# Graph attention: TensorE sums a tile's 49 weighted slots ahead of, not behind, the next tile's gathered half

## The chip, the cores and the metric

The kernel runs on 1 core of one Trainium2 chip. The metric is the device time of one execution in microseconds (us). TensorE (PE) multiplies matrices, VectorE (DVE) and ScalarE (ACT) work element by element, GpSimd (POOL) issues the indirect DMAs (gathers by index), and SyncE (SP) issues the plain ones. Each engine runs its own instruction stream in order and waits for the others through semaphores.

## The reference, cut to what matters

Four graph layers run one after the other on 3125 nodes with 64 features and 103125 edges sorted by destination. The first of them holds two attention convolutions; only these are touched by the change:

```python
def _gatv2_conv(x, src, dst, Wl, bl, Wr, br, att, bias, Hh, Cc):
    xl = (x @ Wl + bl).reshape(N, Hh, Cc)
    xr = (x @ Wr + br).reshape(N, Hh, Cc)
    e = jax.nn.leaky_relu(xl[s] + xr[d], NEG_SLOPE)
    logits = jnp.einsum('ehc,hc->eh', e, att)
    m = jax.ops.segment_max(logits, d, num_segments=N)
    a = jnp.exp(logits - m[d])
    denom = jax.ops.segment_sum(a, d, num_segments=N)
    a = a / (denom[d] + 1e-16)
    out = jax.ops.segment_sum(xl[s] * a[:, :, None], d, num_segments=N)
    return out.reshape(N, Hh * Cc) + bias
```

Here s and d are the sources and destinations with self loops added. Layer 1 has 12 heads of 12 channels, layer 2 has 1 head of 64 channels. ("Layer" means one of these two from here on.)

## The kernel before

`attend` does one attention layer. It is called twice, for layer 1 and for layer 2. The destination nodes are cut into 25 tiles of 128 (0 to 24), one node to a partition. A node's incoming edges lie in slots along the free axis: 24 slots whose source rows TensorE picks by one-hot matrices, 24 slots whose source rows GpSimd gathers with one indirect DMA for each slot, and one slot of the node's own. That makes NS = 49. A row is wd = 156 numbers wide in layer 1 and 65 in layer 2. Nodes with more edges have them in extra blocks of 8 slots; only the first tiles have such blocks. Slots beyond a tile's need are gathered in groups of four or blanked.

The engines work on different tiles at once, with two buffers (b = 0, 1) for the gathered rows G, the slots z and the sum's PSUM bank. For each tile t:

- GpSimd fetches the own rows of tile t+1 (L1692) once `own_free` says that VectorE is done with that buffer (VectorE's step for the own slot of tile t-1, L1897 and L1899), and then gathers tile t's rows (L1717, 16 to 24 DMAs). Extra blocks come behind them (L1700).
- TensorE, in its step t (L1786), does the sums of extra blocks of tile t-1, then `add_picked(t+1)`: the picked half of the next tile, 8 groups in layer 1 and 4 in layer 2, each the own row (L1744) plus the one-hot products (L1771). Then `add_gathered(t+1)`: 8 or 4 groups, each the own row (L1744) plus the gathered rows (L1756). It waits first until all gathers of tile t+1 have landed. Groups go through four PSUM banks in turn. Last comes the sum of tile t (L1795): 49 float32 matmuls with the identity that add the weighted slots of z into one bank, once `wgt_ready` says that VectorE has weighted them (L1919).
- ScalarE, for each tile, takes the exponential of the logits (L1949) and then copies the 16 or 8 groups of tile t+1 from PSUM into z (L1937). That copying waits until the sum of tile t-1 has been made, since it writes the same buffer of z.
- VectorE, for each tile t, prepares tile t+1's one-hot matrices and own row (L1823 to L1830), scores the picked slots (L1892) and the own slot (L1897), waits until ScalarE has copied all gathered groups of tile t, scores these (L1902), reduces to logits (L1904 to L1909), takes over and divides the sum of tile t-1 (`finish`, L1873 to L1882, waits for that sum), and after the exponential weights the slots (L1917, L1919).

No queue is planned by costs; the order within each engine is the order of the code, and the loops are rolled (two tiles to a turn, the last by itself).

```python
            def tile(t, b, i, last):
                extras(pe, prev, nx, sum_extra)
                pe.reg_mov(prev, extra_of(pe, g, t))
                if not last:
                    add_picked(t + 1, 1 - b)
                    add_gathered(t + 1, 1 - b, i + b)
                wait_count(pe, wgt_ready, t + 1, g["pe_turns"])
```

Of the kernel before, what the change touches and what calls it, by code (L numbers as in the profile page):

```python
# [74 lines left out]
def wait_count(eng, sem, count, turns):  # L75


    eng.wait_ge(sem, count)
    eng.sem_inc(turns, 1)
# [39 lines left out]
def bank(g, i):  # L119

    return g["banks"][:, i, :]
# [1415 lines left out]
def extra_of(eng, g, t):  # L1537

    return eng.value_load(g["info"][0:1, 6, bass.ds(t, 1)], min_val=0, max_val=SB * U)


def list_halves(eng, g, t):

    return eng.value_load(g["info"][0:1, 7, bass.ds(t, 1)], min_val=1, max_val=LB // LH)
# [8 lines left out]
def attend(nc, g, heads, chans, att, bias, left, both, thirds, result):  # L1553
# [8 lines left out]
    with ExitStack() as ctx:  # L1562
# [42 lines left out]
        def tiles(eng, tile):  # L1605

            with eng.Fori(0, T // 2) as i:
                tile(2 * i, 0, i, False)
                tile(2 * i + 1, 1, i, False)
            tile(T - 1, 0, T // 2, True)  # L1610

        def extras(eng, prev, n, body):

            blocks = eng.snap(prev, min_val=0, max_val=SB * U)
            with eng.If(blocks > 0):
                with eng.Fori(0, blocks) as e:
                    body(e, eng.snap(n, min_val=0, max_val=SB * U))
                    eng.reg_add(n, n, 1)
            with eng.Else():
                eng.sem_inc(g[turns_of[eng]], 1)  # L1620
# [3 lines left out]
        def counters(eng, name, turns):  # L1624

            turns_of[eng] = turns
            prev, n = eng.alloc_register(f"{name}_prev_{s.id}"), eng.alloc_register(f"{name}_extra_{s.id}")
            eng.reg_mov(prev, 0)
            eng.reg_mov(n, 0)
            return prev, n  # L1630
# [101 lines left out]
        @block.tensor  # L1732
        def _(pe):
            prev, nx = counters(pe, "pe", "pe_turns")

            gathered = [pe.alloc_register(f"pe_gathered{b}_{s.id}") for b in range(2)]
            for b in range(2):
                pe.reg_mov(gathered[b], 0)

            def own_first(out, b):  # L1740

                for third in range(3):
                    row = own_thirds[:, b, third, :].unsqueeze(1).to_broadcast([P, gw, wd])
                    pe.matmul(out, g["ident_b"][:, :], row, start=(third == 0), stop=False, skip_group_check=True)  # L1744

            def add_gathered(t, b, i):

                pe.reg_add(gathered[b], gathered[b], list_halves(pe, g, t) * (LH * 16))
                wait_count(pe, g_in[b], pe.snap(gathered[b], min_val=1, max_val=T * LB * 16), g["pe_turns"])
                wait_count(pe, blank[b], i * (2 * (LB // LH - 1)) + 2 * (LB // LH - 1), g["pe_turns"])  # L1750
                pe.sem_inc(gi_free[b], 1)
                for k in range(nl):
                    wait_count(pe, z_copied, t * (ng + nl) + ng + k + 1, g["pe_turns"])
                    out = bank(g, k % ZB)[:, 0:gw * wd]
                    own_first(out, b)
                    mm = pe.matmul(out, g["ident"][:, :], G[:, b, k * gw:(k + 1) * gw, :].rearrange("p k w -> p (k w)"),  # L1756
                                   start=False, stop=True, skip_group_check=True)
                    mm.then_inc(z_ready, 1)

            def add_picked(t, b):  # L1760

                wait_count(pe, own_split, t + 1, g["pe_turns"])
                wait_count(pe, pick_ready, t + 1, g["pe_turns"])
                for k in range(ng):
                    wait_count(pe, z_copied, t * (ng + nl) + k + 1, g["pe_turns"])
                    out = bank(g, k % ZB)[:, 0:gw * wd]
                    own_first(out, b)
                    for c in range(gw):
                        at = k * gw + c
                        for third in range(3):  # L1770
                            mm = pe.matmul(out[:, c * wd:(c + 1) * wd], pick[:, b, at * P:(at + 1) * P],  # L1771
                                           thirds[:, at, third, :], start=False, stop=(c == gw - 1 and third == 2),
                                           skip_group_check=True)
                    mm.then_inc(z_ready, 1)

            def sum_extra(e, n):

                wait_count(pe, x_wgt, n + 1, g["pe_turns"])
                for c in range(B):
                    mm = pe.matmul(bank(g, 6)[:, 0:wd], g["ident"][:, :], GX[:, c, :], start=(c == 0), stop=(c == B - 1))  # L1780
                mm.then_inc(x_sum, 1)

            add_picked(0, 0)
            add_gathered(0, 0, 0)

            def tile(t, b, i, last):  # L1786
                extras(pe, prev, nx, sum_extra)
                pe.reg_mov(prev, extra_of(pe, g, t))
                if not last:
                    add_picked(t + 1, 1 - b)  # L1790
                    add_gathered(t + 1, 1 - b, i + b)
                wait_count(pe, wgt_ready, t + 1, g["pe_turns"])
                wait_count(pe, num_taken, t + 1, g["pe_turns"])
                for k in range(NS):
                    mm = pe.matmul(bank(g, 4 + b)[:, 0:wd], g["ident"][:, :], z[:, b, k, :], start=(k == 0),  # L1795
                                   stop=(k == NS - 1))
                mm.then_inc(sum_ready, 1)
            tiles(pe, tile)
            extras(pe, prev, nx, sum_extra)

# [699 lines left out]
```

## Time and profile before

| | |
|---|---|
| time, median of 3 runs | 6391.77 us (6391.4 to 6391.79) |
| the profiled execution | 6387.43 us, span 6385.3 us |
| busy in the span | PE 2251.2 us (35%), DVE 2946.7 us (46%), ACT 965.2 us (15%), POOL 3477.2 us (54%) |
| mean granted TensorE clock | 0.780 of full speed |
| layer 1 (`attend`) | from about 2247 to 3480 us |
| layer 2 (`attend`) | from about 3599 to 4520 us |

The two calls of `attend` take about a third of the span. No engine is busy all the time in them, so the busy shares say little. The timeline says more: a row gives the start of an instruction (or of a run of equal ones), its duration, and in brackets how long the engine had been idle and which event ended that.

### The profile page before, as it was taken

To read this page: it belongs to the slowest core of one execution; us is meant where nothing else is said; L and a number is where in the kernel's file an instruction comes from. 1 tells how busy PE (TensorE), PEld (TensorE's weight loads), DVE (VectorE), ACT (ScalarE), POOL (GpSimd) and SP (SyncE) were. 2 spreads that over 40 slices of the span, in tenths; PEclk is the share of its full clock that TensorE was granted. 3 is DMA by queue.
4 is the path that set the end of the run, shared out by engine and by line. 5 is a ranking of instruction groups with operands and counts; after the bars stand their busy time and mean duration, and the time that the engine had idled before them with its cause. 6 is when DMAs were issued, how large, how long until landed. Compare 5 with 4: busy or idle time off the path is not lost. (4 is left out here: it accounts for less than half of the span.)

```text
span 6385.3 us, 82908 instructions
## 1 busy us (share of the span) xinstructions
PE 2251.2 (35%) x19219; PEld 1733.9 (27%) x19220; DVE 2946.7 (46%) x4993; ACT 965.2 (15%) x1397; POOL 3477.2 (54%) x3335
## 2 busy tenths in 40 slices
PE   2001212210000646777786456677496300000001
PEld 1001112110000424655565245556482100000000
DVE  9315677764534545756675233444344322222221
ACT  0201112210058011221221101111004100000000
POOL 0365777677720057657553367766100277777774
PEclk9999999999955668988898577888698755555555
DMA  9320000000068433222221233322309432222221
GB/s 412 116 30 11 5 5 6 6 4 3 5 212 307 165 64 65 61 57 59 55 55 31 48 38 46 49 47 46 136 2 367 166 50 51 54 53 53 49 50 35
DMA packets 360018, 490.75 MB, mean 77 GB/s; under 512 B 242303, under 2 KB 266112, under 8 KB 359936
## 3 DMA queue, kind: packets, MB, share of 16 engines
q0 software_dynamic: 118064, 135.36, 13.1%
q1 hardware_dynamic: 225072, 271.66, 12.7%
q10 hardware_dynamic: 16800, 82.74, 3.1%
q8 instruction: 38, 0.62, 0.0%
q14 instruction: 44, 0.36, 0.0%
HBM read 367.05 MB, written 122.44 MB: 77 GB/s over the span
## 5 line engine op out<-in xcount | busy, mean ns | idle before, releaser
L1717 POOL DMA_INDIRECT gathered<-TAB,gat_idx x1000 | 1190.1, 1190 | 319.0 <-issue 302.2
L874 POOL DMA_INDIRECT PAIR<-pair,pair_at x876 | 963.3, 1100 | 339.5 <-issue 339.2
L2214 POOL DMA_INDIRECT e_rows<-FEATURES,e_idx x876 | 840.9, 960 | 274.7 <-issue 266.3
L1744 PE MATMUL banks<-own_thirds,ident_b 128*128 128x468 bf16 (+1 forms) x1800 | 483.7, 381 | 572.6 <-DMA gathered<-TAB,gat_idx 506.6
L1795 PEld LDWEIGHTS banks<-at_z,ident 128*128 128x128 f32 x4900 | 616.6, 194 | 37.5 <-issue 30.9
L1795 PE MATMUL banks<-at_z,ident 128*128 128x156 f32 (+1 forms) x4900 | 617.0, 289 | 20.8 <-DVEq L1921 20.8
L2322 DVE TENSOR_TENSOR e_z<-e_rows,e_attr 128x512 f32 x116 | 80.3, 692 | 928.2 <-DMA e_rows<-FEATURES,e_idx 849.1
L802 PE MATMUL banks<-differs,ident_b 128*128 128x32 bf16 (+6 forms) x3642 | 191.9, 221 | 843.6 <-DVEq L746 843.6
L1937 ACT COPY at_z<-banks 128x468 f32<-128x468 f32 (+1 forms) x600 | 309.5, 528 | 1131.6 <-PE banks L1756 822.2
L2393 PE MATMUL banks<-ident,oxt 128*64 128x128 f32 x25 | 6.7, 419 | 1324.2 <-ACT oxt L2381 1324.2
L802 PEld LDWEIGHTS banks<-differs,ident_b 128*128 128x128 bf16 x3642 | 183.5, 119 | 849.2 <-issue 849.2
L1902 DVE SCALAR_TENSOR_TENSOR at_zt<-at_z,arow 128x3600 f32<-128x3600 f32 (+1 forms) x50 | 143.5, 2870 | 543.7 <-ACT at_z L1937 543.7
L1744 PEld LDWEIGHTS banks<-own_thirds,ident_b 128*128 128x128 bf16 x1800 | 172.0, 104 | 794.5 <-issue 741.4
L2393 PEld LDWEIGHTS banks<-ident,oxt 128*64 128x64 f32 x25 | 3.3, 156 | 1325.5 <-issue 1324.4
L1692 POOL DMA_INDIRECT own<-TAB,nidc x50 | 49.5, 989 | 523.4 <-DVEq L1899 258.1
L1756 PE MATMUL banks<-gathered,ident 128*128 128x468 f32 (+1 forms) x600 | 314.2, 609 | 0.0
L1307 PE MATMUL banks<-cv_parts,A 128*128 128x192 bf16 x1875 | 175.3, 253 | 367.3 <-DVEq L1155 367.3
L2237 POOL DMA_INDIRECT e_rows<-FEATURES,nid_i x4 | 3.8, 941 | 501.0 <-PEq L2149 500.0
L1904 DVE TENSOR_REDUCE lg<-at_zt 128x588 f32<-128x7056 f32 (+1 forms) x50 | 273.1, 5462 | 1.7
L1307 PEld LDWEIGHTS banks<-cv_parts,A 128*128 128x128 bf16 x1875 | 160.0, 101 | 374.6 <-DVEq L1155 371.1
L1771 PE MATMUL banks<-thirds,at_pick 128*128 128x156 bf16 (+1 forms) x3600 | 233.9, 214 | 0.0
L1771 PEld LDWEIGHTS banks<-thirds,at_pick 128*128 128x128 bf16 x3600 | 210.0, 99 | 57.8 <-issue 4.4
(408 smaller groups left out, 4530.5 us busy)
## 6 DMA issues: line engine op xcount, KB each, us to landing
PAIR<-fill ACTq DMA_DIRECT2D x25, 3200.0 KB, 34.7
rows<-PAIR SPq DMA_DIRECT2D x100, 800.0 KB
prow<-PAIR SPq DMA_DIRECT2D x25, 3200.0 KB
at_codes<-CODES SPq DMA_DIRECT2D x50, 768.0 KB
KEPT<-A SPq DMA_DIRECT2D x25, 800.0 KB, 14.6
A<-KEPT SPq DMA_DIRECT2D x25, 800.0 KB, 22.1
gathered<-TAB,gat_idx POOLq DMA_INDIRECT x1000
PAIR<-pair,pair_at POOLq DMA_INDIRECT x876
```

The lines of the kernel that those rows point to most:

```text
L802: pe.matmul(out[:, 0:upto(k)], g["ident_b"][:, :], differs[:, 0:upto(k), k], start=False, stop=False, skip_group_check=True)
L874: pool.indirect_dma_start(g["PAIR"], at, pair[:, k, c, :], None, bounds_check=OFF - 1, oob_is_err=False).then_inc(rest_out if j else first ...
L1307: mm = pe.matmul(summed(n, 2)[:, j, :], A[:, src, d * P:(d + 1) * P], third(l, src).rearrange("p i f -> p (i f)"), start=(src == 0), stop= ...
L1717: pool.indirect_dma_start(G[:, b, c, :], None, left, at).then_inc(g_in[b], 16)
L1744: pe.matmul(out, g["ident_b"][:, :], row, start=(third == 0), stop=False, skip_group_check=True)
L1756: mm = pe.matmul(out, g["ident"][:, :], G[:, b, k * gw:(k + 1) * gw, :].rearrange("p k w -> p (k w)"), start=False, stop=True, skip_group_ ...
L1771: mm = pe.matmul(out[:, c * wd:(c + 1) * wd], pick[:, b, at * P:(at + 1) * P], thirds[:, at, third, :], start=False, stop=(c == gw - 1 and ...
L1795: mm = pe.matmul(bank(g, 4 + b)[:, 0:wd], g["ident"][:, :], z[:, b, k, :], start=(k == 0), stop=(k == NS - 1))
L1902: st.after(dve.scalar_tensor_tensor(out=zt[:, LS:NS, :], in0=zb[:, LS:NS, 0:hc], scalar=0.0, in1=free_bcast(arow[:, :], NS - LS, 0), op0=A ...
L1904: st.after(dve.tensor_reduce(lg[:, :, :], by_head(zt[:, :, :]), AX.X, ALU.add))
L1937: act.copy(z[:, b, k * gw:(k + 1) * gw, :].rearrange("p k w -> p (k w)"), bank(g, k % ZB)[:, 0:gw * wd]).then_inc(z_copied, 1)
L2214: pool.indirect_dma_start(G[:, k, c, :], None, table, at).then_inc(g_in[q], 16)
```

## The change

In TensorE's step for tile t the gathered half of tile t+1 moves from ahead of the sum of tile t to behind it. No instruction is added or removed; the other engines' streams are as before.

```diff
                 if not last:
                     add_picked(t + 1, 1 - b)
-                    add_gathered(t + 1, 1 - b, i + b)
                 wait_count(pe, wgt_ready, t + 1, g["pe_turns"])
                 wait_count(pe, num_taken, t + 1, g["pe_turns"])
                 for k in range(NS):
                     mm = pe.matmul(bank(g, 4 + b)[:, 0:wd], g["ident"][:, :], z[:, b, k, :], start=(k == 0),
                                    stop=(k == NS - 1))
                 mm.then_inc(sum_ready, 1)
+                if not last:
+                    add_gathered(t + 1, 1 - b, i + b)
             tiles(pe, tile)
```

## Rows read from the trace of the kernel before

**Rows 1.** Timeline, layer 1: start, duration, engine, line, operation, count, [idle before <-releaser]
```profile
2839.52 3.91 DVE L1902 SCALAR_TENSOR_TENSOR at_zt<-at_z,arow 128x3600 f32<-128x3600 f32 x1 [22.73 <-ACT at_z L1937]
...
2862.09 3.90 DVE L1919 TENSOR_TENSOR at_z<-at_z 128x3600 f32<-128x3600 f32 x1
...
2862.09 0.76 PE L1744 MATMUL banks<-own_thirds,ident_b 128*128 128x468 bf16 x3
...
2873.12 13.15 PE L1795 MATMUL banks<-at_z,ident 128*128 128x156 f32 x98
...
2873.97 0.95 POOL L1692 DMA_INDIRECT own<-TAB,nidc  x1 [22.81 <-DVEq L1899]
...
2874.19 3.91 DVE L1902 SCALAR_TENSOR_TENSOR at_zt<-at_z,arow 128x3600 f32<-128x3600 f32 x1 [1.10 <-ACT at_z L1937]
...
2896.42 3.90 DVE L1919 TENSOR_TENSOR at_z<-at_z 128x3600 f32<-128x3600 f32 x1
...
2930.41 13.15 PE L1795 MATMUL banks<-at_z,ident 128*128 128x156 f32 x98
...
2931.49 3.91 DVE L1902 SCALAR_TENSOR_TENSOR at_zt<-at_z,arow 128x3600 f32<-128x3600 f32 x1 [23.49 <-ACT at_z L1937]
```

**Rows 2.** Timeline, layer 1: VectorE in its first and last tiles
```profile
2321.01 3.90 DVE L1919 TENSOR_TENSOR at_z<-at_z 128x3600 f32<-128x3600 f32 x1
...
2336.64 3.91 DVE L1902 SCALAR_TENSOR_TENSOR at_zt<-at_z,arow 128x3600 f32<-128x3600 f32 x1 [4.41 <-ACT at_z L1937]
...
2472.94 3.90 DVE L1919 TENSOR_TENSOR at_z<-at_z 128x3600 f32<-128x3600 f32 x1
...
2487.34 3.91 DVE L1902 SCALAR_TENSOR_TENSOR at_zt<-at_z,arow 128x3600 f32<-128x3600 f32 x1 [3.18 <-ACT at_z L1937]
...
2522.83 3.90 DVE L1919 TENSOR_TENSOR at_z<-at_z 128x3600 f32<-128x3600 f32 x1
...
2553.74 3.91 DVE L1902 SCALAR_TENSOR_TENSOR at_zt<-at_z,arow 128x3600 f32<-128x3600 f32 x1 [19.33 <-ACT at_z L1937]
...
3435.15 3.91 DVE L1902 SCALAR_TENSOR_TENSOR at_zt<-at_z,arow 128x3600 f32<-128x3600 f32 x1 [3.22 <-ACT at_z L1937]
```

**Rows 3.** Timeline, layer 1: the sum of its last tile
```profile
3457.03 3.90 DVE L1919 TENSOR_TENSOR at_z<-at_z 128x3600 f32<-128x3600 f32 x1
...
3461.28 15.04 PE L1795 MATMUL banks<-at_z,ident 128*128 128x156 f32 x98 [14.06 <-DVEq L1921]
```

**Rows 4.** Timeline, layer 2: one tile
```profile
3907.55 1.13 PE L1744 MATMUL banks<-own_thirds,ident_b 128*128 128x390 bf16 x3 [12.57 <-DMA gathered<-TAB,gat_idx]
...
3914.43 11.05 PE L1795 MATMUL banks<-at_z,ident 128*128 128x65 f32 x98
...
3915.43 1.83 DVE L1902 SCALAR_TENSOR_TENSOR at_zt<-at_z,arow 128x1600 f32<-128x1600 f32 x1 [11.03 <-ACT at_z L1937]
...
3925.62 0.23 DVE L1873 COPY num<-banks 128x65 f32<-128x65 f32 x1 [3.81 <-PE banks L1795]
...
3930.59 1.82 DVE L1919 TENSOR_TENSOR at_z<-at_z 128x1600 f32<-128x1600 f32 x1
```

**Rows 5.** Timeline, layer 2: tiles 4 and 24
```profile
3844.50 1.83 DVE L1902 SCALAR_TENSOR_TENSOR at_zt<-at_z,arow 128x1600 f32<-128x1600 f32 x1 [12.57 <-ACT at_z L1937]
...
4472.80 0.67 PE L1744 MATMUL banks<-own_thirds,ident_b 128*128 128x390 bf16 x3 [0.96 <-ACT at_z L1937]
...
4478.46 1.82 DVE L1902 SCALAR_TENSOR_TENSOR at_zt<-at_z,arow 128x1600 f32<-128x1600 f32 x1 [1.92 <-ACT at_z L1937]
```

**Rows 6.** Timeline, layer 2: TensorE after short idle times; last tile's sum
```profile
4298.76 1.14 PE L1744 MATMUL banks<-own_thirds,ident_b 128*128 128x390 bf16 x3 [4.31 <-DMA gathered<-TAB,gat_idx]
...
4420.47 0.94 PE L1744 MATMUL banks<-own_thirds,ident_b 128*128 128x390 bf16 x3 [2.81 <-DMA gathered<-TAB,gat_idx]
...
4495.28 14.96 PE L1795 MATMUL banks<-at_z,ident 128*128 128x65 f32 x69 [6.78 <-DVEq L1921]
```

**Rows 7.** Layer 2, last sum: window, us, busy PE PEld DVE ACT POOL, granted clock, DMA
```profile
4495.30:4516.30 21.00, 21.00 (x98) 20.93 (x98) 0.00 (x0) 0.00 (x0) 0.00 (x0) 0.50 0.00 1
```

## Prediction

> **What bounds the kernel now.** I read the timeline of both `attend` calls engine by engine, since the page's busy shares are averages over four graph layers. Two instants of each tile t carry the argument: the start of L1902, when VectorE has tile t's gathered slots, and the end of L1919, when tile t's weights are ready for the sum.
>
> In layer 1 [rows 1] two tiles take 2931.49 - 2839.52 = 91.97 us, 46.0 each. Inside:
>
> - L1902 to the end of L1919 is 2865.99 - 2839.52 = 26.5 us for tile 10 and 2900.32 - 2874.19 = 26.1 for tile 11. I use 26.3.
> - Tile 10's weights are ready at 2865.99, but its sum starts at 2873.12, behind tile 11's gathered half. Tile 11's are ready at 2900.32, but its sum starts at 2930.41, 30.1 us later: TensorE stands waiting for tile 12's gathers, with the sum queued behind them.
> - The gathered half takes 12.1 us from its first matmul (2862.09) to L1902 (2874.19), ScalarE's copies in it. The sum takes 13.15.
> - GpSimd's row L1692 waited 22.81 us for VectorE's L1899, the step after the own slot of tile 11, and went on at 2873.97. The gathers of tile 12 come behind it and VectorE gets them at 2931.49. So the loop that sets the pace is gathers, gathered half, VectorE, permission for the gathers two tiles on. The sum is not in it: VectorE is scoring the next tile while TensorE sums.
>
> Layer 2 [rows 4] is similar but shorter: L1902 to the end of L1919 takes 3932.41 - 3915.43 = 17.0 us, of which 3.81 is VectorE waiting in L1873 for the sum of the tile before. TensorE had waited 12.57 us for gathers ahead of this.
>
> **The change part by part.** No instruction is added, no DMA is moved; GpSimd's and SyncE's streams are untouched. What moves is one wait. The sum's wait for the weights of tile t now stands ahead of the gathered half of t+1. Queued behind it on TensorE are that half and everything later. ScalarE waits for it to copy, VectorE waits for the copies, and SyncE's list load waits for `gi_free`, which the gathered half gives; that load is two tiles ahead and stays covered.
>
> This closes a new loop: weights of t, sum of t, gathered half of t+1, L1902 of t+1, weights of t+1. No second buffer opens it. The old order had the sum beside VectorE's scoring; that cover is gone.
>
> *Layer 1, steady tiles.* 26.3 + 0.4 (in the last tile the weights were ready at 3460.86 and the sum began at 3461.28 [rows 3]) + 13.15 + 12.1 = 52.0 us per tile. The gathers now land ahead of it: from GpSimd's permission (2873.97) to the gathered half took at most 2931.49 - 12.1 - 2873.97 = 45.4 us [rows 1], and permission for tile t+1 comes about 7 us (2873.09 - 2865.99) after the weights of t-1, while the sum of t ends 52 + 13.6 us after these. That leaves 13 us of slack. The first four picked groups of t+2 follow the gathered half at once, the other four wait for ScalarE, which first does the exponential. They end before the weights, by how much the trace doesn't show; I estimate 2 to 3 us.
>
> Is the clock up when the sum starts? An idle time of 4.31 us and more is followed by a first group at 1.13 to 1.14 us, the half-clock duration; after 2.81 us it was 0.94, between this and 0.67 [rows 5, 6]. So a gap of 2 to 3 us is a toss-up. Started after 14.06 us of idling, layer 1's sum took 15.04 instead of 13.15 [rows 3, 1]: the clock came back during it. I add 0.5 of the 1.9: 52.5 us per tile, bounds 52.0 and 53.9.
>
> From tile 4 to tile 24 before took 3435.15 - 2553.74 = 881.4 us [rows 2]. Now 20 x 52.5 = 1050: +168.6 (bounds +158.6, +196.6).
>
> *Layer 1, tiles 0 to 3* [rows 2]. Weights of tile 0 are ready at 2324.91; + 0.4 + 13.2 + 12.1 = 2350.6 for L1902 of tile 1 instead of 2336.64, +14.0. Tile 2 waits for gathers behind extra blocks that themselves wait for VectorE, so I let it carry 14.0 and add none. Weights of tile 2 come at 2476.84 + 14.0; + 25.7 = 2516.5 against 2487.34, +29.2. Weights of tile 3 at 2526.73 + 29.2; + 25.7 = 2581.6 against 2553.74, +27.9. Layer 1: +28 + 169 = +197.
>
> *Layer 2, steady tiles.* Here the clock decides. After the gathered half TensorE does all four picked groups of t+2 (a bank each, nothing to wait for), ends about 3.4 us after L1902 and idles until the weights, some 10 us on. That is longer than the idle times that ended at half clock. The trace has one sum of this layer that began after such a gap, in the last tile: after 6.78 us of idling it ran its 98 matmuls (each of the 49 shows as two) in 21.0 us, at a granted clock of 0.50 to the end, which is the 1.2 GHz level of 1.2 and 2.4 [rows 6, 7]. The same 98 take 11.05 when they follow the gathered half directly [rows 4]. Thus now every sum would take 21.1. The gathered half behind it starts at half clock too: 3915.43 - 3907.55 = 7.9 us to L1902 instead of 4478.46 - 4472.80 = 5.7 [rows 4, 5]. VectorE's part loses its wait: 17.0 - 3.81 + 0.4 = 13.5 us. Loop: 13.5 + 0.4 + 21.1 + 0.1 + 7.9 = 43.0 us per tile. Bounds: 40.8 if the gathered half finds the full clock, 44.8 if it stays low throughout (5.7 by the ratio of a first group's 1.13 to 0.67 is 9.7, an estimate from these rows).
>
> Before, tile 4 to tile 24 took 4478.46 - 3844.50 = 634.0 us, 31.7 each [rows 5]. Now 20 x 43.0 = 860: +226 (bounds +182, +262). Tiles 0 to 3 wait for gathers and extra blocks longer than a sum: +2 (bounds 0 and +20, two more slow sums on the path). At the end, VectorE's last tile no longer waits for a sum, -3.4. Layer 2: +225.
>
> A rule speaks against this slow sum. The Trainium skill ("TensorE: Matmul & The Clock Gate", Part 1: The HAM clock gate) says that once sustained work has raised the clock, whatever follows runs at 2.4 GHz. Layer 1's last sum does that; layer 2's last sum, equally unbroken but of 65 columns, doesn't. By the rule the total would be that of the second rival; by the row it is the sum below.
>
> *Total.* +197 + 225 = +422 on the profiled execution's 6387.4 us (2 us more than its span) gives 6809; the median of the runs is 4 us above that execution. I say 6810.
>
> **The rivals.**
>
> 1. *Both loops close, layer 2 at half clock* (above). Own range: low 6387 + 187 + 179 = 6753, high 6387 + 225 + 279 = 6891. For it: each link is a wait in the code, and both clock cases have a row. Against: only one sum of layer 2 shows the half clock. Chance 0.80.
> 2. *Loops close, but layer 2's sums regain the full clock.* At layer 1's loss of 1.9 us (11.05 + 1.9 = 13.0): 13.5 + 0.4 + 13.0 + 0.1 + 5.7 = 32.7 us per tile, 20 x 32.7 = 654, +20. Total 6387 + 197 + 20 = 6604. If they never lose it: 30.8 us, below the 31.7 of before, which the gathers set; +0, total 6584. For it: layer 1's row, and the skill's rule. Against: the 21.0 us of [rows 7]. Chance 0.13.
> 3. *Faster: the sum fits into the wait for gathers.* Tile 11's sum has 30.1 us of waiting to hide in and needs 13.2 [rows 1]. If that held for all tiles, sums would be free, and a gathered half that follows one would begin at full clock, 2.2 us earlier (7.9 - 5.7). In 25 tiles of layer 2 and every second of layer 1, 37 x 2.2 = 81: 6306. It decides wherever weights are ready 13.2 us before the next gathers land. Against: tile 10 misses this now (weights at 2865.99, while tile 11's half began at 2862.09), and once one tile misses it, the next weights come 26.3 us after L1902 while its gathers have long landed. Chance 0.04.
> 4. *Nothing moves*: the wait changes place but gathers still end last in every tile. Needs the same condition as 3, without the clock's gain. Chance 0.01. Some mixture of 1 and 2 has the remaining 0.02.
>
> **How the numbers follow.** The predicted time is rival 1's, 6810. Leaving out 2 to 4 drops 0.2, so the range is that of 1, widened on the low side for sums that are slow only in part: 6690 to 6890. A measurement of this kernel tells about 0.2% (13 us) from no change. Slower by more than that: 1, 2 and the mixture, 0.95. Faster: 0.04. Within: 0.01.
>
> **What would show it.** In the changed kernel's profile: L1902 rows 52 to 54 us apart in layer 1 and about 43 in layer 2; sums that start 0.4 us after L1919 and wait for L1921 in nearly every tile; L1744's wait for the gathers nearly gone; GpSimd's L1692 waiting longer for L1899; L1873's wait for the sum gone; L1795 with 65 columns near 215 ns instead of 113 (21.0 and 11.05 us over 98), granted clock 0.50 under it. The prediction is wrong if layer 2's sums run at full clock (then about 6600), or if L1902 follows something other than the sum and the gathered half.

## The result and the profile after

| | before | after |
|---|---|---|
| median | 6391.78 us (4 runs, 6391.4 to 6393.22) | 6792.76 us (4 runs, 6788.11 to 6794.53) |
| ratio | 1 | 1.0626, 95% interval 1.0607 to 1.0644 |
| the profiled execution | 6387.43 us, span 6385.3 | 6794.53 us, span 6792.4 |
| mean granted TensorE clock | 0.780 | 0.633 |

The kernel is 401 us slower. The mean clock says little of the change: it lay between 0.656 and 0.781 in executions of the kernel before that took the same time, and from 200 to 1760 us, ahead of both layers, it was 1.00 in the execution profiled before and 0.50 in the one after. VectorE's and ScalarE's lines after TensorE's edit are one higher than before (L1902 is now L1903, L1919 is L1920, L1921 is L1922), the sum is L1794.

The groups of instructions, matmuls of the sum in both layers: busy us and mean ns of one, idle us ahead of them and what ended it. First the kernel before:

```profile
L1795 PE MATMUL banks<-at_z,ident 128*128 128x156 f32 x2450 | 330.6, 297 | 14.1 <-DVEq L1921 14.1
...
L1795 PE MATMUL banks<-at_z,ident 128*128 128x65 f32 x2450 | 286.4, 280 | 6.8 <-DVEq L1921 6.8
```

and the changed kernel:

```profile
L1794 PE MATMUL banks<-at_z,ident 128*128 128x65 f32 x2450 | 515.3, 410 | 232.0 <-DVEq L1922 232.0
L1794 PE MATMUL banks<-at_z,ident 128*128 128x156 f32 x2450 | 345.1, 305 | 78.2 <-DVEq L1922 78.2
```

(Neighbouring matmuls overlap in the profile, so the mean of one times their number is more than the busy time.) The same 2450 matmuls of 65 columns keep TensorE busy for 515.3 us instead of 286.4, those of 156 columns for 345.1 instead of 330.6. The weights now end TensorE's idle time ahead of the sum, 310.2 us in all instead of 20.9.

Layer 1, one tile of the timeline after; it answers to [rows 1]:

```profile
2895.47 3.91 DVE L1903 SCALAR_TENSOR_TENSOR at_zt<-at_z,arow 128x3600 f32<-128x3600 f32 x1 [17.85 <-ACT at_z L1938]
...
2913.07 1.33 PE L1744 MATMUL banks<-own_thirds,ident_b 128*128 128x468 bf16 x3 [13.67 <-ACT at_z L1938]
...
2918.01 3.90 DVE L1920 TENSOR_TENSOR at_z<-at_z 128x3600 f32<-128x3600 f32 x1
...
2922.27 13.22 PE L1794 MATMUL banks<-at_z,ident 128*128 128x156 f32 x98 [2.30 <-DVEq L1922]
...
2947.44 3.95 DVE L1903 SCALAR_TENSOR_TENSOR at_zt<-at_z,arow 128x3600 f32<-128x3600 f32 x1 [18.42 <-ACT at_z L1938]
```

The chain reads straight down: weights at 2921.91, sum at 2922.27, 13.22 us, the gathered half, L1903 at 2947.44. That is 52.0 us from one L1903 to the next. TensorE waits for no gathers in it; between the fourth and the fifth picked group it waits 13.67 us for ScalarE, ends the picked half 2.30 us ahead of the weights, and the sum starts at full clock.

Layer 2, one tile; it answers to [rows 4]:

```profile
4297.32 1.83 DVE L1903 SCALAR_TENSOR_TENSOR at_zt<-at_z,arow 128x1600 f32<-128x1600 f32 x1 [21.23 <-ACT at_z L1938]
...
4304.12 0.23 DVE L1874 COPY num<-banks 128x65 f32<-128x65 f32 x1 [0.42 <-DVE lg L1910]
...
4309.08 1.82 DVE L1920 TENSOR_TENSOR at_z<-at_z 128x1600 f32<-128x1600 f32 x1
...
4311.26 19.00 PE L1794 MATMUL banks<-at_z,ident 128*128 128x65 f32 x88 [10.44 <-DVEq L1922]
...
4332.19 1.18 PE L1744 MATMUL banks<-own_thirds,ident_b 128*128 128x390 bf16 x3
...
4340.20 1.83 DVE L1903 SCALAR_TENSOR_TENSOR at_zt<-at_z,arow 128x1600 f32<-128x1600 f32 x1 [23.01 <-ACT at_z L1938]
```

The busy time by engine in windows over the end of that sum and the gathered half (window, us, PE, PEld, DVE, ACT, POOL, granted clock, DMA share, GB/s):

```profile
4319.00:4332.00 13.00, 13.00 (x63) 13.00 (x63) 0.00 (x0) 0.00 (x0) 9.65 (x12) 0.50 0.16 28
4332.00:4336.00 4.00, 4.00 (x11) 2.26 (x11) 0.00 (x0) 0.48 (x1) 3.08 (x4) 0.50 0.14 27
4336.00:4340.00 4.00, 4.00 (x25) 2.09 (x24) 0.00 (x0) 1.46 (x3) 3.08 (x4) 0.88 0.23 29
```

TensorE idles 10.44 us, then the sum runs at half clock to its end, and the gathered half brings the clock back after some 4 us. VectorE's wait for the sum (3.81 us in [rows 4]) is gone; the 0.42 us ahead of its L1874 are for its own L1910.

Tiles 1 and 3 of layer 2 differ from the rest: their sums came after a short idle time and were slow all the same. The sum of tile 1, and two windows within it (same columns as above):

```profile
3925.84 19.72 PE L1794 MATMUL banks<-at_z,ident 128*128 128x65 f32 x98 [1.78 <-DVEq L1922]
```

```profile
3925.90:3927.30 1.40, 1.40 (x13) 1.40 (x14) 0.00 (x0) 0.00 (x0) 1.09 (x2) 1.00 0.95 391
3927.50:3945.50 18.00, 18.00 (x86) 18.00 (x86) 4.13 (x8) 0.00 (x0) 13.72 (x15) 0.50 0.32 26
```

It began at full clock after 1.78 us of idling, fell to half within 2 us and stayed there. Tile 3's did the same after 1.60 us (19.4 us); tile 2's, after 1.11 us, kept the full clock (11.1 us).

### The profile page after: what moved, and what is told of

It reads as the page before. It is cut to its first block and busy times, and to the rows that moved or that the text cites. A ratio compares the mean times of both kernels' runs of the same rounds, so it can differ in the third digit from the quotient of the medians.

```text
span 6792.4 us, 82908 instructions
## 1 busy us (share of the span) xinstructions
PE 2499.1 (37%) x19219; PEld 1982.4 (29%) x19220; DVE 2944.7 (43%) x4993; ACT 959.8 (14%) x1397; POOL 3359.1 (49%) x3335
## 5 line engine op out<-in xcount | busy, mean ns | idle before, releaser
L1717 POOL DMA_INDIRECT gathered<-TAB,gat_idx x1000 | 1074.7, 1075 | 342.3 <-issue 303.6
L1794 PE MATMUL banks<-at_z,ident 128*128 128x156 f32 (+1 forms) x4900 | 860.4, 357 | 310.3 <-DVEq L1922 310.3
L1794 PEld LDWEIGHTS banks<-at_z,ident 128*128 128x128 f32 x4900 | 851.4, 261 | 318.0 <-issue 318.0
L1903 DVE SCALAR_TENSOR_TENSOR at_zt<-at_z,arow 128x3600 f32<-128x3600 f32 (+1 forms) x50 | 143.6, 2872 | 1029.5 <-ACT at_z L1938 1029.5
L1756 PE MATMUL banks<-gathered,ident 128*128 128x468 f32 (+1 forms) x600 | 292.8, 572 | 0.0
L1905 DVE TENSOR_REDUCE lg<-at_zt 128x588 f32<-128x7056 f32 (+1 forms) x50 | 273.1, 5462 | 1.7
L1771 PE MATMUL banks<-thirds,at_pick 128*128 128x156 bf16 (+1 forms) x3600 | 253.2, 223 | 0.0
L1771 PEld LDWEIGHTS banks<-thirds,at_pick 128*128 128x128 bf16 x3600 | 228.3, 103 | 69.0 <-issue 23.8
```

What stands on the lines that cost most here:

```text
L1717: pool.indirect_dma_start(G[:, b, c, :], None, left, at).then_inc(g_in[b], 16)
L1903: st.after(dve.scalar_tensor_tensor(out=zt[:, LS:NS, :], in0=zb[:, LS:NS, 0:hc], scalar=0.0, in1=free_bcast(arow[:, :], NS - LS, 0), op0=A ...
L1905: st.after(dve.tensor_reduce(lg[:, :, :], by_head(zt[:, :, :]), AX.X, ALU.add))
```

## The experiments

Each kernel was timed beside the kernel before on the same chip, and ratios are to that. The kernel before took 6382.19 us beside l1_only, l2_only, after_half and filled, 6388.36 beside before_half, odd_first, before_own_mid and after_own_mid, and 6390.28 beside filled62, wide and own_mid_list. "Changed kernel" is the kernel after.

### One layer at a time

The edit of the changed kernel for l2_only; l1_only has `heads > 1` in both places:

```diff
                 if not last:
                     add_picked(t + 1, 1 - b)
+                    if not (heads == 1):
+                        add_gathered(t + 1, 1 - b, i + b)
...
-                if not last:
+                if not last and (heads == 1):
                     add_gathered(t + 1, 1 - b, i + b)
```

> The new order in layer 1 only. Theory: +194 us, by the shift of L1902 of tile 24 in the two traces, so 6586 us. Rival (the cost lies in the clock, thus in layer 2 alone): 6392 to 6420 us.

> The new order in layer 2 only. Theory: +206 us, so 6598 us; the two layers' costs add up to that of the whole change. Rival (layer 2 is bound by the gathers, the sum hides): 6392 us.

l1_only: 6580.53 us, ratio 1.0315 (1.0298 to 1.0332), +198 us on 6382.19. l2_only: 6587.15 us, ratio 1.0324 (1.0307 to 1.0342), +205 us. The two add up to 403, the whole change is 401: two separate losses of nearly equal size, within 5 us of the increments expected (+194 and +206).

### Half a sum, in either order

The sum leaves out 24 of the 49 slots, so the output is another one; only the time is of use. The edit is the same in the changed kernel (after_half) and in the kernel before (before_half):

```diff
-                for k in range(NS):
-                    mm = pe.matmul(bank(g, 4 + b)[:, 0:wd], g["ident"][:, :], z[:, b, k, :], start=(k == 0),
+                for k in range(NS // 2, NS):
+                    mm = pe.matmul(bank(g, 4 + b)[:, 0:wd], g["ident"][:, :], z[:, b, k, :], start=(k == NS // 2),
```

> The changed kernel, but the sum leaves out slots 0 to 23 and adds 25 of 49. Theory (the sum is in the loop): 24 x 0.268 us less per tile in layer 1, 10.3 less in layer 2 until gathers bind; about 150 and 200 us less, 6440 us. Rival (the sum is beside the path and something else is the loop): 6793 us.

> The kernel before, but the sum leaves out slots 0 to 23 and adds 25 of 49. Theory (the sum is hidden behind VectorE's scoring in the old order): within 20 us of 6392 us. Rival (any TensorE work costs its length): 6.4 us per tile of layer 1 and 5.4 of layer 2 less, about 6100 us.

after_half: 6437.99 us, ratio 1.0087 (1.007 to 1.0104); it is 56 us slower than the kernel before and the changed kernel 401, so about 345 us less. before_half: 6351.8 us, ratio 0.9942 (0.9925 to 0.9959), 37 us less, more than the 20 expected: a miss. The same 24 slots per tile are worth nine times as much in the new order. In the old one the sum is not wholly off the path: L1902 of layer 2's tile 24 came at 4453.72 us instead of 4478.46 [rows 5], while that of layer 1 came at 3440.99 instead of 3435.15 [rows 2]. So it was worth something in layer 2, where VectorE waits 3.81 us for it [rows 4]: with half the sum VectorE's part, L1902 to the end of L1919, is 13.3 to 13.6 us instead of 16.7 to 17.0. Another 10 us come from layer 2's last sum, which nothing covers (10.9 instead of 21.1 us).

### The clock in layer 2

Idle-time matmuls between the picked half and the wait for the weights (filled62 has 62 of them):

```diff
                     add_picked(t + 1, 1 - b)
+                    if heads == 1:
+                        for _ in range(50):
+                            row = own_thirds[:, 1 - b, 0, :].unsqueeze(1).to_broadcast([P, gw, wd])
+                            pe.matmul(bank(g, 7)[:, 0:gw * wd], g["ident_b"][:, :], row, start=True, stop=True,
+                                      skip_group_check=True)
```

> The changed kernel with 50 idle-time matmuls (bf16, 390 columns, into an unused bank, their result unread) between the picked half and the wait for the weights, in layer 2 only. Theory (loop plus clock): the sum of 65 columns starts at full clock and takes 11 us instead of 21, the gathered half 5.7 instead of about 7; the loop of layer 2 falls from 41.8 to 31 us per tile, the gathers (34.8 us in tiles 4 to 9) then set part of it; total about 6600 us. Rival (the clock isn't the matter, a sum after idling is slow for another reason, or more work on TensorE costs time): 6793 us or more.

> As filled, with 62 idle-time matmuls instead of 50, so that nothing is left of the gap ahead of the sum of layer 2. Theory (the sums that were still slow in filled lost the clock in the last 2 us of the gap): no slow sum from tile 4 to 23, 5 or 6 x 12 us less than filled, but up to 2 us a tile where the filling itself reaches past the weights: 6570 to 6610 us. Rival (these sums are slow whatever stands ahead of them): 6624 us or more.

filled: 6624.04 us, ratio 1.0379 (1.0361 to 1.0396), 24 more than the 6600 expected. filled62: 6585.5 us, ratio 1.0301 (1.0284 to 1.0318). The sum of filled62's tile 12, and the window over it (same columns as above):

```profile
4309.58 1.82 DVE L1908 SCALAR_TENSOR_TENSOR at_zt<-at_z,arow 128x1600 f32<-128x1600 f32 x1 [9.89 <-ACT at_z L1943]
...
4323.52 6.66 PE L1799 MATMUL banks<-at_z,ident 128*128 128x65 f32 x58
4329.79 4.85 PE L1799 MATMUL banks<-at_z,ident 128*128 128x65 f32 x42
...
4340.14 1.83 DVE L1908 SCALAR_TENSOR_TENSOR at_zt<-at_z,arow 128x1600 f32<-128x1600 f32 x1 [10.54 <-ACT at_z L1943]
```

```profile
4323.50:4334.60 11.10, 11.08 (x99) 11.08 (x100) 3.90 (x8) 0.00 (x0) 8.81 (x11) 1.00 0.36 48
```

Useless work made the kernel 207 us faster than the changed one: the sum takes 11.1 us instead of 21.1, and the loop is 4340.14 - 4309.58 = 30.6 us in this tile, instead of 41.8 on average. In filled, where 1.7 to 2.1 us of idling were left ahead of each sum, 6 of the 20 sums of tiles 4 to 23 were still slow (18.7 to 21.1 us); with 62, which left less than 0.1 us, all of them were fast. What is left against the kernel before, 195 us, is layer 1's loss (198 by l1_only), so layer 2 at full clock is as fast as in the old order (31.5 us per tile from tile 4 to 24, the waits for gathers in tiles 5 to 8 included, against 31.7).

Twice the columns in each matmul of layer 2's sum:

```diff
                 for k in range(NS):
-                    mm = pe.matmul(bank(g, 4 + b)[:, 0:wd], g["ident"][:, :], z[:, b, k, :], start=(k == 0),
+                    n = 2 if heads == 1 and k < NS - 1 else 1
+                    mm = pe.matmul(bank(g, 4 + b)[:, 0:n * wd], g["ident"][:, :],
+                                   z[:, b, k:k + n, :].rearrange("p k w -> p (k w)"), start=(k == 0),
                                    stop=(k == NS - 1))
```

> The changed kernel, but each matmul of the sum of layer 2 streams 130 columns (slots k and k+1) instead of 65; only the first 65 columns of the bank are read, so the result is the same. Theory (the narrow stream doesn't bring the clock back): the sum begins at half clock, regains the full one as layer 1's does, and takes 14 to 15 us instead of 21.1 with twice the columns; 22 x 6.5 = 145 us less, about 6640 us. Rival (the clock stays low for another reason, such as the idle time before it): twice the columns cost more, over 6793 us.

6598.39 us, ratio 1.0327 (1.031 to 1.0344), 194 us less than the changed kernel where 145 had been expected. One sum, and its two windows:

```profile
4323.16 7.03 PE L1795 MATMUL banks<-at_z,ident 128*128 128x130 f32 x48 [10.44 <-DVEq L1924]
4329.80 5.92 PE L1795 MATMUL banks<-at_z,ident 128*128 128x130 f32 x52
```

```profile
4323.20:4326.20 3.00, 3.00 (x14) 3.00 (x15) 1.25 (x3) 0.00 (x0) 2.39 (x3) 0.52 0.51 104
4326.20:4335.80 9.60, 9.60 (x88) 9.53 (x87) 2.65 (x6) 0.00 (x0) 6.21 (x9) 1.00 0.28 26
```

It begins after the same 10.44 us of idling at 0.52, but goes on at 1.00 after 3 us and is done in 12.6 us, with twice the columns. So neither the idle time nor float32 nor the 98 matmuls with a weight load each (the same in both) keep the clock low to the end: the sum with 65 columns stays low, this one doesn't. The gathered half behind it begins at full clock; where gathers don't hold it up it takes 5.5 us from the sum's end to VectorE's scoring, instead of 6.9 on average; that and the shorter sum are what the expectation had too small. Tile 1's sum, which in the changed kernel fell to half clock after 1.78 us of idling, kept the full clock here:

```profile
3918.27 11.13 PE L1795 MATMUL banks<-at_z,ident 128*128 128x130 f32 x98 [1.73 <-DVEq L1924]
```

### The new order only where the sum had room

```diff
                     add_picked(t + 1, 1 - b)
+                    if not (heads > 1 and b == 1):
+                        add_gathered(t + 1, 1 - b, i + b)
...
-                if not last:
+                if not last and (heads > 1 and b == 1):
                     add_gathered(t + 1, 1 - b, i + b)
```

> The new order only in the odd tiles of layer 1, whose weights are ready about 30 us before their sum starts in the old order. Theory: the sum now fits under the wait for the gathers, the gathered half starts at full clock, 2 to 3 us less for each of ten pairs: 6365 to 6375 us. Rival (the sum ahead always closes the loop): about 6490 us, half of layer 1's loss.

6421.44 us, ratio 1.0052 (1.0036 to 1.0069): 33 us slower, a miss for both. Tiles 10 to 12 and tiles 18 to 20:

```profile
2835.60 3.91 DVE L1905 SCALAR_TENSOR_TENSOR at_zt<-at_z,arow 128x3600 f32<-128x3600 f32 x1 [19.54 <-ACT at_z L1940]
...
2898.55 16.26 PE L1796 MATMUL banks<-at_z,ident 128*128 128x156 f32 x98 [4.49 <-DVEq L1924]
...
2926.76 3.91 DVE L1905 SCALAR_TENSOR_TENSOR at_zt<-at_z,arow 128x3600 f32<-128x3600 f32 x1 [20.90 <-ACT at_z L1940]
...
3197.91 3.91 DVE L1905 SCALAR_TENSOR_TENSOR at_zt<-at_z,arow 128x3600 f32<-128x3600 f32 x1 [18.17 <-ACT at_z L1940]
...
3288.70 3.91 DVE L1905 SCALAR_TENSOR_TENSOR at_zt<-at_z,arow 128x3600 f32<-128x3600 f32 x1 [20.77 <-ACT at_z L1940]
```

The sum ahead begins after 4.49 us of idling, runs its first part at half clock, and takes 14.8 to 16.3 us instead of 13.15 (tiles 5 to 23). The pair from tile 10 to 12 takes 91.2 us, 0.8 less than the 92.0 of [rows 1]: the gain is nearly eaten. The pair from 18 to 20 takes 90.8 us; in the kernel before it took 86.0 (3198.40 to 3284.35 us), since the late tiles have 16 gathers instead of 20 and wait less. There the sum, not the gathers, ends last. So the order does gain a little while the gathers leave room: the scoring of tile 16 (L1905 here) began at 3107.78 us, 8.0 ahead of the kernel before (3115.76). The four pairs after it lose 42 us.

The room was smaller than I had counted. In the kernel before, tile 11's weights are ready at 2900.32 and its sum starts 30.1 us later [rows 1], but the gathered half itself, from 2916.58 on, fills the last 13.8 us of these. A sum that moves ahead has the 16.3 us up to then, about what it takes when it begins at half clock (0.4 + 16.3). For tile 19 there are 11.5 us (3259.2 to 3270.72), less than even a fast sum needs. The first lines of the two gathered halves in the kernel before:

```profile
2916.58 1.33 PE L1744 MATMUL banks<-own_thirds,ident_b 128*128 128x468 bf16 x3 [20.39 <-DMA gathered<-TAB,gat_idx]
...
3270.72 1.33 PE L1744 MATMUL banks<-own_thirds,ident_b 128*128 128x468 bf16 x3 [15.64 <-DMA gathered<-TAB,gat_idx]
```

### The permission for the gathers

The prediction named GpSimd's wait for VectorE's L1899 as a link of the old order's loop. GpSimd gathers 12 slots ahead of it instead of none; then SyncE also loads the index list ahead of the store it used to stand behind.

```diff
-                if not last:
-                    wait_count(pool, nid_in[1 - b], 16 * (i + 1 + b), g["pool_turns"])
-                    wait_count(pool, own_free, t + 1, g["pool_turns"])
-                    own_rows(1 - b)
...
                 for j in range(1, LB // LH):
+                    if j == 3 and not last:
+                        wait_count(pool, nid_in[1 - b], 16 * (i + 1 + b), g["pool_turns"])
+                        wait_count(pool, own_free, t + 1, g["pool_turns"])
+                        own_rows(1 - b)
```

and for own_mid_list, on top of it, in SyncE's step (shortened: the bounds assertion and the else-branches are left out, and so is the count of `res_ready`, raised by 2 to keep it positive):

```diff
                     load_list(t + 1, 1 - b)
+                with sp.If(t > 1):
+                    store(t - 1, t - 2)
...
-                with sp.If(t > 0):
-                    store(t, t - 1)
             tiles(sp, tile)
+            store(T - 1, T - 2)
```

> The kernel before, but GpSimd gathers the first 12 slots of tile t before it waits for the permission to fetch the own rows of t+1. Theory (permission sets the pace of the old order in layer 1): layer 1 falls from 45 us per tile to about 37, bounded by TensorE and VectorE, layer 2 by a few us: 6180 to 6250 us. Rival (the gathers themselves set the pace): 6392 us.

> The same edit of GpSimd's order on the changed kernel. Theory: gathers are already ahead of the new loop, so within 15 us of 6793 us. Rival (gathers that come late are the cause of the loss): well below 6793 us.

> before_own_mid, and SyncE issues the load of the next index list ahead of the store of a finished tile instead of behind it. In before_own_mid GpSimd waited 6 to 7 us for a list in every second tile of layer 1. Theory (that wait is on the path): 3 to 6 us per pair of tiles less, 6200 to 6250 us. Rival (the gathers or TensorE set the end anyway): 6267 us.

before_own_mid: 6267.19 us, ratio 0.981 (0.9794 to 0.9827), 121 us faster, but 17 above the expected range: layer 1 fell to 39.6 us per tile and not to 37, while layer 2 gained some 33 us in all, against a few expected. after_own_mid: 6788.44 us, ratio 1.063 (1.0612 to 1.0647), no different from the change alone: earlier gathers are worth nothing in the new order. own_mid_list: 6223.93 us, ratio 0.9742 (0.9725 to 0.9758), the fastest kernel of this study. The waits of the kernel before in 2740 to 3050 us (us in total, times, longest):

```profile
POOL own L1692 <- DVEq L1899: 65.1, 3, 22.8
...
PE banks L1744 <- DMA gathered<-TAB,gat_idx: 60.5, 3, 20.4
```

of before_own_mid:

```profile
PE banks L1744 <- DMA gathered<-TAB,gat_idx: 31.1, 3, 10.5
POOL gathered L1713 <- DMA gat_idx<-AIDX: 20.4, 3, 7.2
```

and of own_mid_list:

```profile
PE banks L1746 <- DMA gathered<-TAB,gat_idx: 24.3, 4, 8.4
```

The permission wait is gone, the next one (the index list) shows, and goes too. Layer 1's tiles 4 to 24 take 44.1, 39.6 and 38.0 us each in the three kernels.

## Why the prediction was right

Predicted 6810 us, range 6690 to 6890, measured 6792.76; rival 1, both loops closed and layer 2 at half clock, is what happened. Its mechanism held; two of its terms were off, and they went opposite ways.

- **The closed loop.** Shown by every tile of the profile after, and by after_half against before_half and after_own_mid against before_own_mid: 24 slots less are worth 345 us instead of 37, and earlier gathers nothing instead of 121.
- **Layer 1.** Predicted 52.5 us per tile; L1903 went from 2581.19 in tile 4 to 3629.27 in tile 24, 52.4 each. The toss-up on the clock came out as 7 slow sums of 20 (14.9 us), 0.6 us a tile against the 0.5 taken. (A toss-up at 1.9 us would have been 0.95; 7 of 20 at 1.7 us came out near the 0.5 by luck.) At tile 4 the shift was 2581.19 - 2553.74 = 27.5 us (predicted 27.9), at tile 24 3629.27 - 3435.15 = 194.1 (predicted 197).
- **Layer 2.** The slow sum was right: 21.1 us in every tile from 4 to 24, as the one row of the last tile had it [rows 6, 7]. That it would hold for all of them was a bet on one row, put at 0.80. VectorE's part was 13.2 to 13.6 us against 13.5. The term that was off is the gathered half, 8.0 us from the sum's end to L1902 (0.1 + 7.9). It took 7.8 us in the tile above (4332.40 to 4340.20), but 6.9 on average, since the clock comes back in it sooner in three tiles of four: the loop is (4883.70 - 4047.45) / 20 = 41.8 us, not 43.0, so +202 instead of +226.
- **Layer 2, tiles 0 to 3.** Taken as +2, measured 4047.45 - 3844.50 = 203.0 us of shift at tile 4 less the 195.9 with which layer 2 begins, so 7.1. Three of the four sums were slow there (21.1, 19.7 and 19.4 us in tiles 0, 1 and 3), two of them after less than 2 us of idling, where the prediction had no slow sum as its expected case; the bound of +20 held.
- **The signs.** The waits came as listed. The 215 ns are the sum's length over 98 matmuls (21.14 / 98 = 216 ns); the profile's mean of one, in which neighbours overlap, went from 280 to 410 ns. [rows 3] has the weights ready at 3457.03 + 3.90 = 3460.93, not 3460.86, and the sum starts 0.36 us after them in nearly every tile, not 0.4.
- **The rule of the Trainium skill** ("TensorE: Matmul & The Clock Gate", Part 1: The HAM clock gate), that the full clock follows sustained work, fits layer 1's sums and wide. It doesn't fit the 65-column sum, 21.1 us of unbroken work at 0.50. Here the measurement decides, and rival 2, which rested on that rule and on layer 1's row, fell by it; filled62 shows that its loop (30.8 us predicted, 30.3 to 30.6 measured) would have been right at full clock, wherever the gathers didn't hold it up.
- **Rival 3** (faster) was put as "wherever weights are ready 13.2 us before the next gathers land". odd_first shows that the room was miscounted there: of tile 11's 30.1 us only 16.3 lie ahead of the gathered half, 11.5 in tile 19, and the sum needs up to 16.3 rather than 13.2, as it begins after an idle gap. What that leaves is the 8.0 us by tile 16 of layer 1, lost again in the tiles with 16 gathers. Layer 2 was not tried. There, in the kernel before, tile 5's weights are ready at 3897.33 us and the gathered half begins at 3907.55 [rows 4]; a sum moved between them would need 11.05 us at full clock and finds 10.2.

## What to carry to other kernels

Before moving an instruction ahead of another one's wait, ask what it waits for itself, and whether that comes, through other engines, out of the work now queued behind it: if so a loop is closed, and its length (all its links added up) is the new time per turn. Here a reduction that overlaps the next item's scoring was cheap where it was (half of it was worth 37 us), however late it seemed to start. And look at what an order does to TensorE's idle gaps: the same sum cost 11.1 us behind other matmuls and 21.1 us after 10 us of idling, and some sums were slow (19.4 and 19.7 us) after less than 2 us of it.

## What the runs showed of the hardware that was not expected

- A sum of 98 float32 matmul passes with 65 columns, begun at the half clock (granted 0.50), stayed there for all its 21.1 us, in tile 0 and in every tile from 4 to 24 of layer 2; with 130 columns it was at 1.00 after some 3 us in the tile shown, and done in 12.6 to 14.1 us in tiles 4 to 23.
- The sum of 65 columns lost the full clock after short idle times as well: after 1.78 and 1.60 us (19.7 and 19.4 us), and in filled 6 of 20 were slow behind 1.7 to 2.1 us. With 130 columns it kept it after 1.73 us (11.13 us).
- At full clock after a short wait that sum took 11.13 us with 65 columns (tile 2 of the changed kernel) and 11.13 us with 130 (tile 1 of wide): twice the columns cost nothing there. TensorE's weight loads were busy nearly all the time in both (11.08 of 11.10 us in filled62, 9.53 of 9.60 us in wide).
- Idle-time matmuls into an unread bank, 62 in each tile of layer 2, took 207 us off the changed kernel.
